# Loads, banks and VectorE's order in an attention and expert kernel on eight cores

## The edit

Loads: wk is loaded first, then wq and wv in halves of 512 columns, in the order wq, wv, wv, wq, after step 11 of the accumulation (before: step 9; wq, wk, wv whole). bv is added in the emptying of "V" from a row broadcast to 128 partitions, and the two "B" units (bv through wo) are gone. First units: K, then half of Q, then one quarter of V, in six banks in turn; 20 and 8 extra matmuls whose output is not used stand behind the first two modulation rows. The other half of Q and the rest of V become fillers of head 0, and the query chunks run in the order 0, 2, 1, 3. The 24 accumulations of rows three to five are spread eight each over heads 0, 1 and 2; the sixth row's two units move from head 11 to head 14. VectorE's layernorm chains are cut into pieces at steps of their own, and ScalarE's inverse square roots move from steps 3 and 11 to steps 2 and 8.

```diff
+CHUNK = (0, 2, 1, 3)
 def units_of(h):
...
+    if h == 0:
+        u += [("V", 0, 1), ("V", 0, 2), ("Q", 0, 2), ("Q", 0, 3), ("V", 0, 3)]
+        u += [("T", 1, 0), ("T", 1, 1)] + [("Q", 1, j) for j in range(4)]
+    elif h == 1:
+        u += [("K", 1, j) for j in range(4)] + [("M", 2, 0), ("M", 2, 1)]
+        u += [("V", 1, j) for j in range(4)]
...
     if h == 14:
-        u += [("G", 0, 0)]
+        u += [("M", 5, 0), ("M", 5, 1), ("G", 0, 0)]
...
-         + [("Q", 0, j) for j in range(4)] + [("K", 0, j) for j in range(4)]
-         + [("V", 0, 0), ("V", 0, 1)])
+         + [("K", 0, j) for j in range(4)] + [("Q", 0, 0), ("Q", 0, 1), ("V", 0, 0)])
...
+    def bank(u):
+        k = UNIT[u]
+        return cols(P[k % 6 // 2], k % 2, 512) if k < len(FIRST) - 1 else MISC
...
-        q.wait_ge(sem["acc_step"], 9)
-        load_w(q, 0, wq_h)
+        q.wait_ge(sem["acc_step"], 11)
         load_w(q, 1, wk_h)
-        load_w(q, 2, wv_h)
+        load_half(q, 0, wq_h, 0, "wq_half")
+        q.dma_start(BVb[:, :], bv_h.ap().broadcast_to([128, DM])).then_inc(sem["bv_in"], 16)
+        load_half(q, 2, wv_h, 0, "wv_half")
+        load_half(q, 2, wv_h, 1, "w_in2")
+        load_half(q, 0, wq_h, 1, "w_in0")
...
-            if h >= 2 and s == 3:
+            if h >= 2 and s == 2:
                 q.wait_ge(sem["ln2_stat"], h - 1)
                 rsqrt(q, 2, 1).then_inc(sem["ln2_rstd"])
-            if h >= 2 and s == 11:
+            if h >= 2 and s == 8:
                 q.wait_ge(sem["ln3_stat"], h - 1)
...
+    def awake(q, n):
+        for _ in range(n):
+            q.matmul(PV, ident[:, :], cols(borow, 0, 512), start=True, stop=True)
...
-        for _ in units(q, FIRST[:-2]):
+        for _ in units(q, FIRST[:2]):
+            pass
+        awake(q, 20)
+        for _ in units(q, FIRST[2:4]):
+            pass
+        awake(q, 8)
+        for _ in units(q, FIRST[4:-1]):
             pass
...
-            if kind == "Q" and j == 3:
+            if kind == "Q" and j % 2 == 1:
...
-            if h < 2 and s % 2 == 1 and (s >= 9 or h == 1) and k < 40:
+            if (h == 0 and s in range(13, 29, 2) or h == 1 and s in range(7, 31, 3)
+                    or h == 2 and s in range(2, 26, 3)):
                 accumulate(q, k)
                 k += 1
-            if 2 <= h <= 9 and s == 28:
+            if 3 <= h <= 10 and s == 26:
...
-            if h >= 2 and s == 1:
-                chain_a(q, h - 2)
...
+            if h >= 2:
+                if s == 1:
+                    ln2_stats(q, h - 2)
+                if h == 3 and s == 2:
+                    chain_c(q, 0)
+                if s == 2 + late:
+                    ln2_centre(q, h - 2)
+                if s == 3 + late:
+                    ln2_scale(q, h - 2)
+                if s == 5 + late // 2:
+                    ln3_stats(q, h - 2)
...
-            if h >= 2 and s == 4:
-                chain_b(q, h - 2)
...
-            if h >= 2 and s == 12:
-                chain_c(q, h - 2)
+                if s == 9:
+                    ln3_centre(q, h - 2)
+                if s == 10:
+                    ln3_scale(q, h - 2)
```

More of the change, by code:

```diff
@@ L53, in units_of @@
     g = h // 2 + 1
-    if g <= LAST:
-        if h == 0:
-            u += [("V", 0, 2), ("V", 0, 3), ("T", 1, 0), ("T", 1, 1)]
+    if h == 0:
[4 more added lines that the diff above has]
+        u += [("V", 1, j) for j in range(4)]
+    elif g <= LAST:
         if h % 2 == 0:
+            u += [("Q", g, j) for j in range(4)]
             if h == 2:
-                u += [("M", 4, 0), ("M", 4, 1)]
-            u += [("Q", g, j) for j in range(4)] + [("K", g, 0), ("K", g, 1)]
+                u += [("M", 3, 0), ("M", 3, 1)]
+            u += [("K", g, 0), ("K", g, 1)]
         else:
@@ L96, in pace @@
         some = units_of(h)
-        wide = [SIZE[u[0]][1] for u in some]
+        wide = [SIZE[u[0]][1] for u in some] if h > 0 else [2] + 6 * [1] + 4 * [2]
         for k in range(len(some)):
@@ L171, in build_program @@
     GBb = sb("GBb", [128, DM], BF16)
+    BVb = nc.alloc_sbuf_tensor_at("BVb", [128, DM], BF16, offset=place[0] - 2 * DM)
     GAMGA = sb("GAMGA", [128, DM], BF16)
@@ L193, in build_program @@
     ctx = [sb("ctx%d" % k, [128, DM], BF16) for k in range(2)]
-    at_pre = place[0]
     pre = [sb("pre%d" % k, [128, DM], BF16) for k in range(2)]
@@ L235, in build_program @@
     q4 = Qn[:, :].rearrange("p (i f t) -> p i f t", i=4, f=NFC)
+    qx4 = Qx[:, :].rearrange("p (i f t) -> p i f t", i=4, f=NFC)
     v4 = Vt[:, :].rearrange("p (i g d) -> p i g d", i=4, g=16)
@@ L257, in sync @@
             q.dma_start(MOD[k % 6][:, :], mod_rows(k)).then_inc(sem["wm_in%d" % (k % 6)], 16)
+        q.wait_ge(sem["wq_half"], 16)
         for t in range(2, 4):
@@ L272, in sync @@
                 recip_trip(q, 2 * h - 1)
+            if h == 3:
+                h2_trip(q, 0)
             if h >= 2:
-                residual_trip(q, h - 2)
+                x_out(q, h - 2)
+            if h >= 3:
+                h2_trip(q, h - 2)
             recip_trip(q, 2 * h)
@@ L285, in sync @@
         for t in (NT - 2, NT - 1):
-            residual_trip(q, t)
-        q.wait_ge(sem["ctx_done"], 2 * NT)
+            x_out(q, t)
+            h2_trip(q, t)
+        q.wait_ge(sem["ctx_done"], 4 * NT)
         for t in range(NT):
@@ L324, in recip_trip @@
         if j >= 1:
-            q.wait_ge(sem["ctx_done"], j)
+            q.wait_ge(sem["ctx_done"], 2 * j)
         q.dma_start(rbc[0:64, :], rc_h.ap()[j % 2:j % 2 + 1, :].broadcast_to([64, DM])
@@ L336, in turn_tiles, with x_out @@
                                   ).then_inc(sem["hT_in"], 16)
-    def residual_trip(q, t):
+    def x_out(q, t):
         q.wait_ge(sem["xn_done"], t + 1)
@@ L342, in residual_trip, with h2_trip @@
                     ).then_inc(sem["xn_out%d" % (t % 2)], 16)
+    def h2_trip(q, t):
         q.wait_ge(sem["h2_done"], t + 1)
@@ L354, in load_w, with load_half @@
                     ).then_inc(sem["w_in%d" % k], 16)
+    def load_half(q, k, w_h, hh, landed):
+        half = slice(512 * hh, 512 * (hh + 1))
+        q.dma_start(W[k][:, :].rearrange("p (f o) -> p f o", f=NFC)[:, :, half],
+                    w_h.ap().rearrange("(f p) o -> p f o", p=128)[:, :, half]
+                    ).then_inc(sem[landed], 16)
     def load_expert(q, e, fc):
@@ L361, in expert_at, with x_and_beta @@
         return 16 + 128 * (e // 4 + 1)
+    def x_and_beta(q, t):
+        q.wait_ge(sem["xr_in%d" % (t % 2)], 16 * (t // 2 + 1))
+        q.tensor_tensor(xr[t % 2][:, :], xr[t % 2][:, :], BETGA[:, :], ALU.add
+                        ).then_inc(sem["xrb_done"])
     def gpsimd(q):
@@ L371, in gpsimd @@
         q.memset(v4[:, :, :, 64:65], 1.0).then_inc(sem["const_done"])
-        q.wait_ge(sem["acc_step"], 9)
-        load_w(q, 0, wq_h)
+        q.wait_ge(sem["const_done"], 1)
+        q.dma_start(borow[0:1, :], bo_h.ap()[:, :]).then_inc(sem["bo_in"], 16)
+        q.wait_ge(sem["acc_step"], 11)
         load_w(q, 1, wk_h)
-        load_w(q, 2, wv_h)
[L376 to L379, removed]
+        load_half(q, 0, wq_h, 0, "wq_half")
[3 more added lines that the diff above has]
+        load_half(q, 0, wq_h, 1, "w_in0")
         for k in range(16, 40):
-            if k == 19:
+            if k == 24:
                 load_w(q, 3, wo_h)
+            if k == 32:
+                q.dma_start(gw_bf[:, :].rearrange("p (f g) -> p f g", f=NFC),
+                            gw_h.ap().rearrange("(f p) g -> p f g", p=128)).then_inc(sem["gw_in"], 16)
+            if k == 34:
+                q.wait_ge(sem["gamga_done"], 1)
+                x_and_beta(q, 0)
             q.wait_ge(sem["acc_step"], k - 2)
@@ L392, in gpsimd @@
                 q.dma_start(MOD[4 + k % 2][:, :], mod_rows(k)).then_inc(sem["gbm_in%d" % (k % 2)], 16)
[L393 to L398, removed]
+            if h > 2:
+                x_and_beta(q, h - 2)
             if h >= 13 and h <= 15:
@@ L434, in scalar @@
         q.wait_ge(sem["const_done"], 1)
-        for g in range(2):
-            q.wait_ge(sem["ln1_stat"], g + 1)
-            rsqrt(q, 0, 2).then_inc(sem["ln1_rstd"])
+        q.wait_ge(sem["ln1_stat"], 1)
+        rsqrt(q, 0, 2).then_inc(sem["ln1_rstd"])
         for n in range(NSTEP):
@@ L445, in scalar @@
                          ).then_inc(sem["exp_done"])
-            if h >= 2 and s == 3:
+            if n == 3:
+                q.wait_ge(sem["ln1_stat"], 2)
+                rsqrt(q, 0, 2).then_inc(sem["ln1_rstd"])
+            if h >= 2 and s == 2:
                 q.wait_ge(sem["ln2_stat"], h - 1)
                 rsqrt(q, 2, 1).then_inc(sem["ln2_rstd"])
-            if h >= 2 and s == 11:
+            if h >= 2 and s == 8:
                 q.wait_ge(sem["ln3_stat"], h - 1)
@@ L454, in scalar @@
                 rsqrt(q, 0, 2).then_inc(sem["ln1_rstd"])
-            if h == 14 and s == 16:
+            if h == 14 and s == 17:
                 gate_exp(q, 0, 0, GATED)
@@ L468, in unit @@
```

(176 more changed lines are left out.)

37 lines of the change are left out of this document (11 added, 26 removed).

## The program it belongs to

```python
# x [8,2048,1024]; LN = layernorm without gain
mod = (silu(c) @ wmod).reshape(8, 6, 1, 1024)
sa, ca, ga, sb, cb, gb = six rows of mod          # ga, gb: sign * max(|.|, 0.25)
h = LN(x) * (1 + ca) + sa
Q, K, V = h @ wq + bq, h @ wk + bk, h @ wv + bv
Q, K, V = each reshaped to (16 heads per batch element, 2048, 64)
attn = softmax(Q @ K.T / 8) @ V                  # row-major reshape: a head is 128 rows of h
out = LN(attn.reshape(8, 2048, 1024) @ wo + bo + h) * gamma + beta
x = x + ga * out
h = LN(x) * (1 + cb) + sb
w = softmax(h @ gate_w + gate_b); w = w * (w >= 0.1); w = w / sum(w)
x = x + gb * sum over 8 experts e of w[e] * (h @ expert_w[e] + expert_b[e])
```

## Baseline

| what | before |
|---|---|
| median of 3 runs (lowest to highest) | 1225.68 us (1225.49 to 1226.66) |
| the profiled execution's own time | 1225.43 us |
| its span (slowest core, core 4) | 1223.9 us |
| spans of the other cores | 1214.2 to 1222.7 us |
| TensorE busy | 1111.9 us (91%) |
| VectorE busy | 680.7 us (56%) |
| ScalarE busy | 515.9 us (42%) |
| longest total wait of TensorE | 39.5 us in 2 times, for `accumulate` |
| next | 19.2 us in 29 times, for the copy of a finished chunk |

### One profiled run, no edit

How to read it: one execution, slowest core, us unless ns; L and a number is a source line. 1 busy time by engine, 2 the same in 40 slices (tenths; PEclk the granted TensorE clock), 3 DMA queues, 4 the chain that set the end, 5 groups by cost and what they waited for, 6 DMA issues and landing times.

```text
span 1223.9 us, 16262 instructions; the slowest of 8 cores (1214.2 to 1223.9 us)
## 1 busy us (share of the span) xinstructions
PE 1111.9 (91%) x5825; PEld 493.0 (40%) x5900; DVE 680.7 (56%) x798; ACT 515.9 (42%) x597; POOL 95.4 (8%) x134
## 2 busy tenths in 40 slices
PE   0369879999999999999899989999999999999997
PEld 0145323434434344354343433444334444444443
DVE  4545786476565755756655444853465333333388
ACT  1016556787878877887687886000000000000000
POOL 0200120000000000000001112101101010000000
PEclk9999899999999999999999999999999999999999
DMA  8996663224152241431226465553501230201023
GB/s 258 192 195 164 196 183 63 77 60 121 36 122 62 70 104 35 86 81 35 53 61 106 77 104 106 95 173 51 87 2 23 46 55 15 69 1 69 1 120 155
DMA packets 78993, 110.49 MB, mean 90 GB/s; under 512 B 47905, under 2 KB 47905, under 8 KB 78914
## 3 DMA queue, kind: packets, MB, share of 16 engines
q1 hardware_dynamic: 55602, 67.40, 20.3%
q0 software_dynamic: 20192, 42.03, 18.6%
q10 hardware_dynamic: 3120, 0.01, 0.1%
HBM read 110.29 MB, written 16.91 MB: 104 GB/s over the span
## 4 chain that ended last, share of the span: by engine, by line
PE 74%; DVE 11%; DMA 6%; DVEq 5%; issue 3%; ACT 0%; SPq 0%; ACTq 0%; POOLq 0%
PE P L627 30%; PE P L580 17%; PE P L496 8%; PE P L568 8%; PE P L528 4%; PE P L507 4%; DMA mod<-wmod 3%; DVEq L794 2%; DVE facc L978 2%; DVE xr L795 1%; DVE raw L768 1%; DVEq L785 1%; DVE st L783 1%; DMA rbc<-recips 1%; PE P L473 1%
## 5 line engine op out<-in xcount | busy, mean ns | idle before, releaser
L444 ACT ACTIVATE PT<-P 128x1024 bf16<-128x1024 f32 x512 | 497.8, 1022 | 148.0 <-PE P L570 135.6
L580 PE MATMUL P<-PT,Vt 128*65 128x512 bf16 x1024 | 271.0, 387 | 19.7 <-DVE raw L768 19.2
L978 DVE SCALAR_TENSOR_TENSOR facc<-P,wgate,facc 128x1024 bf16<-128x1024 f32 x112 | 143.8, 1284 | 201.1 <-PE P L627 195.2
L580 PEld LDWEIGHTS P<-PT,Vt 128*65 128x65 bf16 x1024 | 93.5, 111 | 184.9 <-issue 131.8
L627 PE MATMUL P<-wv_sb,h2T 128*128 128x512 bf16 x500 | 114.3, 383 | 0.7 <-issue 0.2
L627 PE MATMUL P<-wk_sb,h2T 128*128 128x512 bf16 x503 | 110.7, 379 | 0.5
L627 PE MATMUL P<-wo_sb,h2T 128*128 128x512 bf16 x502 | 110.3, 379 | 0.5
L627 PE MATMUL P<-wq_sb,h2T 128*128 128x512 bf16 x453 | 100.5, 379 | 0.6
L568 PE MATMUL P<-Qn,Kt 64*128 64x512 bf16 x256 | 79.6, 382 | 7.0 <-ACT PT L444 5.3
L568 PE MATMUL P<-Qx,Kt 64*128 64x512 bf16 x256 | 80.7, 386 | 0.9 <-ACT PT L444 0.9
L570 PE MATMUL P<-Qn,Kt 64*128 64x512 bf16 x256 | 80.7, 386 | 0.0
(11 more groups left out here) (125 smaller groups left out, 919.3 us busy)
## 6 DMA issues: line engine op xcount, KB each, us to landing
mod<-wmod POOLq DMA_DIRECT2D x32, 512.0 KB, 5.0
xin<-x SPq DMA_DIRECT2D x16, 512.0 KB, 6.6
mod<-wmod SPq DMA_DIRECT2D x16, 512.0 KB, 11.6
xr<-x SPq DMA_DIRECT2D x16, 512.0 KB, 5.2
rbc<-recips SPq DMA_DIRECT2D x32, 256.0 KB, 4.5
xnew<-xr SPq DMA_DIRECT2D x16, 512.0 KB, 5.1
wq_sb<-ew POOLq DMA_DIRECT2D x16, 256.0 KB, 6.1
wk_sb<-ew POOLq DMA_DIRECT2D x16, 256.0 KB, 7.7
```

The source lines that it names most:

```text
L444: q.activation(PT[n % 4][:, :], S[n % 3][:, :], AF.Exp, bias=-3.0, scale=0.125).then_inc(sem["exp_done"])
L580: mm = q.matmul(PV[0:65, :], v4[:, h % 4, 2 * p + i, :], cols(PT[n % 4], i, 512), start=(p == 0 and i == 0), stop=(p == 7 and i == 1))
L978: q.scalar_tensor_tensor(acc, ps[:, :], w, acc, ALU.mult, ALU.add).then_inc(sem["job_free"])
```

## Forecast, written ahead of the run

It looked for gains at the late first score and in head 1, where VectorE is full, against ScalarE's waits for statistics: -17 + 3 - 11 + 2 - 4 + 18 - 4 = -13 us, so 1213 us, within 1192 to 1228 us.

## On the chip

Run time went up by 1.2%.

The changed kernel took 1241.94 us in the median of its runs against 1225.59 us before. The ratio of the undisturbed runs is 1.0118, 95% interval 1.0092 to 1.0143: about 14.5 us slower (0.0118 of 1226 us).

What follows compares the result with a forecast made beforehand.

Steps and rivals of the forecast that it cites:

- The earlier root: Heads' start, ScalarE: inverse square root at step 2 waits for statistics; 1.3 us more in each of 14 heads, 18 us.
- If both roots hold ScalarE for 2 us in each head: Slower case, both steps: 40 us more in place of 18 us, with late weights 1240 us; chance of slower 0.12.
- The further 5 us for late weights: Slower case: late weights eat another 5 us, on the way to 1240 us.
- The first score comes 17 us sooner: Start: first score near 72 us instead of 88.6 us, six projection units in a row; 17 us gained.
- 3 us go back in head 0: Head 0 waits for the second halves of the weights, which land late; some 3 us lost.
- Spreading the accumulations: Head 1, VectorE full: accumulations spread over three heads win about 11 us, less 2 us that head 2 takes back.
- VectorE's smaller pieces: VectorE's work cut into smaller pieces: perhaps 4 us gained.
- the dropped "B" units: The "B" units are gone: about 4 us gained.

## Review

### Why the prediction was wrong

The forecast was 13 us faster, 1213 us, within 1192 to 1228 us; the kernel is 14.5 us slower, 1241.94 us in the median. **The main cause is that ScalarE's inverse square roots (roots, below) for three layernorms reach the front of its queue before the statistics that they need, and hold the exponentials behind them.** With these three put back to their order of before and nearly all else as changed, the kernel took 0.9815 of the time before, against 1.0118 with them: 37 us (31 us by the median of a run's eight cores). TensorE's wait for exponentials fell from 37.0 to 3.8 us on the profiled cores. In the kernel before, moving two of the roots to their earlier steps, and nothing else, cost 50 us.

- *The earlier root costs 1.3 us in each of 14 heads, 18 us.* This mechanism was right, and for the one wait that it was worked out from the size was right too: with the second layernorm's root alone back at step 3, 16 us came back, and at the start of a head TensorE lost 1.78 us in place of 0.57 us, 1.2 us more. **The step that failed is that this was taken as the whole price.** The forecast read one place, the start of a head, and charged that. It charged nothing for the third layernorm's root, moved from step 11 to step 8, nor for a wait that no changed line of ScalarE shows: the second of the two statistics for the first layernorm of the next pair of tiles moved on VectorE from step 11 to step 14, while ScalarE asks for them at step 15 as before. In heads 4 to 13 these two wait 0.19 us and, in the odd heads to 11, 2.57 us; in head 3 on the slowest core 2.9 us and 3.4 us. With the next tiles' statistics alone put back, 7 us came back (4 us by the median of the cores). Together the three cost 37 us, twice the charge; how the rest divides between the third layernorm's root and what the waits do together was not measured.
- *If both roots hold ScalarE for 2 us in each head, 40 us in place of 18 us, the time is 1240 us.* This was named as the way to the other side, and the total came out so (37 us; 1241.94 us), in part by luck. The later of the two, the third layernorm's, waits 0.19 us in most heads and not 2 us; the next tiles' statistics, which this rival did not have, filled its place. The further 5 us for late weights did not come either, head 0 grew by 2.0 us; the accumulations below lost more than that.
- *The first score comes 17 us sooner, 3 us go back in head 0.* Right: the first exponential came 20.9 us sooner by the medians of the cores, head 0 grew by 2.0 us.
- *Spreading the accumulations wins 11 us in head 1, less 2 us in head 2.* This is the second step that failed: 9 us of gain were forecast, 3.7 us of loss came. Head 1 went from 59.3 to 58.1 us, head 2 from 42.2 to 47.1 us, and with the three waits put back head 2 still takes 47.9 us. VectorE's load alone was not what held head 1: on the slowest cores it fell there from 47.8 to 37.3 us, and TensorE's idle time only from 12.6 to 10.0 us. The spare bank is held in head 1 by the third row's units, five VectorE instructions each, which moved there from head 0; in the trace TensorE waits 4.3 us for one of them. That their move took up the gain is argued from this wait, not tried; what holds head 2 was not separated.
- *VectorE's smaller pieces give 4 us, the dropped "B" units 4 us.* With the waits put back, heads 4 to 13 take 392.3 us against 403.6 us before, 11.3 us less; 4.9 us of that are head 11, from 43.9 to 39.0 us, which lost the sixth row. Head 14 took 4.3 us of it back (36.4 to 40.7 us). The "B" units were not priced alone.
- The changes other than ScalarE's waits are worth 0.0185 of 1228 us, 23 us, where 31 us were forecast (13 + 18). So the sum missed by 8 us of gain, the accumulations above all, and by 19 us of loss.

A lower clock is not the cause. Mean granted clock of cores 0 to 3 in the kernel with the three waits put back:

```profile
core 0: 1205.7 us, clock 0.977
core 1: 1200.3 us, clock 0.981
core 2: 1200.9 us, clock 0.981
core 3: 1191.3 us, clock 0.982
```

and in the changed kernel:

```profile
core 0: 1240.1 us, clock 0.976
core 1: 1229.3 us, clock 0.983
core 2: 1221.4 us, clock 0.982
core 3: 1228.0 us, clock 0.982
```

The clocks are alike and the spans differ by 20 to 37 us. Both clocks are below the 0.990 to 0.994 of the kernel before. Part of that is the start, where the record of the kernel before shows full clock while its durations do not (last section), so what the new start loses in clock is not shown.

### What to carry to other kernels

A small instruction that waits, put between the large ones of an engine, costs what it holds up behind it: here a root that computes for 0.29 us and 0.20 us held exponentials for 2.8 us, and an engine that was busy for 41% of the span came to hold up TensorE for 37.0 us. When a producer's pieces move to other steps, list every place where another engine's queue asks for them, also those whose lines the diff doesn't touch, and read for each from the timeline whether the data is there when the queue arrives. Moving a consumer earlier brings nothing while its producer stays where it was: the root that moved from step 3 to step 2 only changed its wait from 1.1 to 2.8 us.

### What the runs showed of the hardware that was not expected

The 28 extra matmuls behind the first modulation rows did not bring the first projections to full speed; how these would run without them was not tried. Two stretches of the changed kernel, with TensorE's granted clock third from the end:

```profile
40.00:60.00 20.00, 13.02 (x65) 7.76 (x66) 11.00 (x13) 0.00 (x0) 1.34 (x3) 0.71 1.05 151
60.00:80.00 20.00, 12.71 (x87) 7.78 (x85) 7.57 (x14) 3.88 (x4) 0.00 (x0) 0.91 1.13 193
```

After 28 extra matmuls and several idle gaps (5.81 us before 41.41 us, 3.71 us before 53.62 us) the mean clock of 40 to 60 us is 0.71, a mixture of the two levels of 1.2 and 2.4 GHz. The 64 matmuls of K took 9.55 us, 2.39 us for each 16, between the 1.91 and 3.57 us that the kernel before showed for the same shape. The same two stretches of the kernel before:

```profile
40.00:60.00 20.00, 7.03 (x25) 3.23 (x26) 11.57 (x11) 0.00 (x0) 2.53 (x4) 1.00 1.05 173
60.00:80.00 20.00, 14.81 (x88) 10.07 (x87) 4.84 (x7) 0.00 (x0) 0.00 (x0) 1.00 1.09 193
```

The records give a clock of 1.00, though 16 such matmuls took 3.57 us at 59 us and 1.91 us at 85 us; there the durations tell the level, and the record does not.

The Trainium skill, "TensorE: Matmul & The Clock Gate", section "Seeing it yourself", warns that single clock events in a trace are not fully reliable. The rows just named agree with that.
